# Two stage seams of a perceiver layer: one key buffer's ones first, row maxima in two parts, the first query projection among the norms

**Trace summary.** How to read it: one execution, slowest core, us unless ns; L and a number is a source line. 1 busy time by engine, 2 the same in 40 slices (tenths; PEclk the granted TensorE clock), 3 DMA queues, 4 the chain that set the end, 5 groups by cost and what they waited for, 6 DMA issues and landing times. The chain is left out here.

```text
span 1607.8 us, 23321 instructions
## 1 busy us (share of the span) xinstructions
PE 1506.4 (94%) x8494; PEld 846.6 (53%) x8494; DVE 1257.0 (78%) x1883; ACT 1040.8 (65%) x1342; POOL 409.7 (25%) x225
## 2 busy tenths in 40 slices
PE   6799999999999979999999999999998864899998
PEld 4466666666666533333333333333345631699996
DVE  5677776776777879999999999999875668477664
ACT  3366666666666778888888888888537841244441
POOL 5445545636555012304000300100005320100002
PEclk9899999999999989999999999999989986799999
DMA  4454444544544455455545454545146036299994
GB/s 183 157 190 152 165 176 136 179 164 151 195 146 144 131 151 132 117 146 161 153 112 151 111 126 114 123 113 130 31 67 134 2 121 253 100 324 351 361 343 137
DMA packets 119776, 254.55 MB, mean 158 GB/s; under 512 B 10152, under 2 KB 26536, under 8 KB 115184
## 3 DMA queue, kind: packets, MB, share of 16 engines
q1 hardware_dynamic: 117632, 248.35, 49.7%
q0 software_dynamic: 1408, 4.46, 0.9%
q10 hardware_dynamic: 624, 0.27, 0.1%
HBM read 182.26 MB, written 61.34 MB: 152 GB/s over the span
## 5 line engine op out<-in xcount | busy, mean ns | idle before, releaser
L748 ACT ACTIVATE att_pr<-att_sc 128x1024 f32<-128x1024 f32 x512 | 496.5, 1022 | 74.1 <-PE att_sc L665 74.1
L798 DVE TENSOR_TENSOR att_tot<-att_tot,att_pr 128x2048 f32<-128x2048 f32 x200 | 467.2, 2336 | 21.1 <-ACT att_pr L748 0.9
L491 DVE CUSTOM_DVE_ANT_0 ctx_size<-ctx_tot,ctx_size 128x512 f32<-128x512 f32 x512 | 333.1, 688 | 131.2 <-PE ctx_tot L411 127.8
L462 ACT ACTIVATE ctx_size<-ctx_dif 128x1024 f32<-128x1024 f32 x256 | 262.7, 1026 | 124.3 <-PE ctx_dif L411 124.3
L665 PE MATMUL att_sc<-g_stacks,att_kst 98*128 98x512 f32 x1024 | 308.9, 424 | 1.5 <-DVE g_stacks L589 1.5
L665 PEld LDWEIGHTS att_sc<-g_stacks,att_kst 98*128 98x128 f32 x1024 | 173.6, 189 | 236.0 <-ACT att_pr L748 210.6
L679 PE MATMUL att_o<-att_pr,att_val 128*32 128x512 f32 x2048 | 272.7, 604 | 2.0 <-issue 1.9
L411 PE MATMUL ctx_dif<-ctx_k_dif,f_q_hi 32*128 32x512 f32 x512 | 129.5, 500 | 9.3 <-DVE ctx_best L491 5.3
L411 PE MATMUL ctx_tot<-ctx_k_sum,f_q_hi 32*128 32x512 f32 x512 | 129.0, 499 | 0.0
L86 PE MATMUL f_proj<-f_wv_hi,g_stacks 128*128 128x512 f32 x320 | 119.8, 417 | 0.0
L86 PE MATMUL f_proj<-g_stacks,f_wk_hi 128*128 128x512 f32 x352 | 119.3, 420 | 0.3 <-DVE f_k_lo L206 0.3
(11 more groups left out here) (282 smaller groups left out, 2113.7 us busy)
## 6 DMA issues: line engine op xcount, KB each, us to landing
m_w<-in_W SPq DMA_DIRECT2D x30, 2048.0 KB, 10.7
att_kst<-keys_scratch SPq DMA_DIRECT2D x192, 256.0 KB, 3.9
f_raw<-in_ctx SPq DMA_DIRECT2D x32, 1024.0 KB, 6.0
keys_scratch<-f_k_hi SPq DMA_DIRECT2D x32, 512.0 KB, 2.8
keys_scratch<-f_k_lo SPq DMA_DIRECT2D x32, 512.0 KB, 3.2
values_scratch<-ctx_v SPq DMA_DIRECT2D x32, 512.0 KB, 3.3
att_val<-values_scratch SPq DMA_DIRECT2D x64, 256.0 KB, 2.7
rows_scratch<-mix_blank SPq DMA_DIRECT2D x1, 3840.0 KB, 23.8
```

What stands on the lines that cost most here:

```text
L462: act.activation(size[:, i % ABS, :], dif[:, :], ACT.Abs).then_inc(s_size, 1)
L491: dve.tensor_tensor_reduce(out=size[:, i % ABS, r * CH:(r + 1) * CH], in0=tot[i % 2][:, r * CH:(r + 1) * CH], in1=size[:, i % ABS, r * CH: ...
L748: act.activation(pr[:, T % SLOTS, 2 * s:2 * s + 2, :], sc[(2 * T + s) % PAIRS][:, :].rearrange("p (j q) -> p j q", j=2), ACT.Exp, scale=SC ...
L798: dve.tensor_tensor(tot[b % 2][:, :, :], so_far, pr[:, T % SLOTS, :, :], ALU.add).then_inc(s_add, 1)
```

**Starting point.**

- time, median of three runs: 1615.36 us (1612.66 to 1617.96)
- the profiled execution, time and span: 1609.56 us, span 1607.8 us
- busy share of the span: TensorE, VectorE, ScalarE: 94%, 78%, 65%
- shift writes of lines 771 and 772, four groups each, min/median/max: 174/176/1747 ns and 179/180/1664 ns
- last reduction of the maxima, line 498: starts at 566.06 us, 0.69 us
- table load ahead of the first exponential: starts at 574.41 us, 1.28 us
- granted clock 1154.6 to 1162.6, 1162.6 to 1172.1, 1172.1 to 1177.9, 1177.9 to 1219.4 us: 1.00, 0.69, 0.62, 1.00

**Reference program.**

```python
h = layernorm(x)
q, k, v = split(h @ Wq.T + bq), split(ctx @ Wk.T + bk), split(ctx @ Wv.T + bv)
x = x + merge(softmax(q @ k.T * scale) @ v) @ Wo.T + bo
h = layernorm(x)
Q, K, V = split(h @ W_Q.T), split(h @ W_K.T), split(h @ W_V.T)
Q, K = layernorm(Q) * qw + qb, layernorm(K) * kw + kb     # per head
...
```

**Patch.** In the first pass, the maxima of the first three groups of heads are reduced eight steps before the end, and those of the last group at the end. In the second pass, GpSimd writes the ones of key buffer 0, waits until the shift rows stand, and writes those of buffers 1 and 2 then; TensorE waits for each at the chunk that first uses it. ScalarE begins with a one-column exponential, which loads its table. At the end of the pass, TensorE projects query tile 0 between the second and the third turn, into bank `acc[0]`; the PSUM banks are now allocated once for both stages, and `self_projections` starts with tile 1.

```diff
--- before.py
+++ after.py
@@ -480,6 +480,12 @@
                         dve.tensor_tensor(k_dif[0][:, at, :], even, odd, ALU.subtract).then_inc(s_pair0, 1)
                         dve.tensor_tensor(k_sum[0][:, at, :], even, odd, ALU.add).then_inc(s_pair0, 1)
 
+            def row_maxima(heads, steps):
+                dve.wait_ge(s_max, 2 * steps)
+                dve.tensor_reduce(c.neg[:, heads, :].rearrange("p h t -> p (h t)"),
+                                  best[:, NT * heads.start:NT * heads.stop, :], AX.X, ALU.max).then_inc(s_best, 1)
+
+            LAST = STEPS - 2 * NT
             for o in range(4, FIRST):
                 low(o)
             for i in range(STEPS):
@@ -493,10 +499,10 @@
                                              op0=ALU.add, op1=ALU.max, accum_out=best[:, at, m:m + 1]).then_inc(s_max, 1)
                 for o in finished(i):
                     low(o)
-
-            dve.wait_ge(s_max, 2 * STEPS)
-            dve.tensor_reduce(c.neg[:, :, :].rearrange("p h t -> p (h t)"), best[:, :, :], AX.X, ALU.max).then_inc(s_best, 1)
-            dve.wait_ge(s_best, 1)
+                if i == LAST:
+                    row_maxima(slice(0, HG * (G - 1)), LAST)
+            row_maxima(slice(HG * (G - 1), H), STEPS)
+            dve.wait_ge(s_best, 2)
 
 
 
@@ -547,8 +553,7 @@
         tot = [sb(f"tot{b}", [P, HG, N]) for b in range(2)]
         rs = sb("rs", [P, N])
         whole = sb("whole", [P, N])
-        sc = [pb(f"sc{s}", [P, 2 * N]) for s in range(PAIRS)]
-        o, den = pb("o", [P, N]), pb("den", [P, N])
+        sc, o, den = c.sc, c.o, c.den
         k_in = [sem(f"k_in{b}") for b in range(CHUNKS)]
         v_in = [sem(f"v_in{b}") for b in range(CHUNKS)]
         s_ones, s_sc, s_exp, s_pv, s_add, s_sum, s_whole = (
@@ -563,12 +568,13 @@
         xh = pr[:, (TILES - 2) % SLOTS - 2, :, :]
         banks = [sc[(2 * TILES - n) % PAIRS][:, half * N:(half + 1) * N] for n in (3, 2, 1) for half in range(2)]
         acc, tp = banks[0:NT], banks[NT:] + [o[:, :], den[:, :]]
+        c.raw = acc + tp
         s_bo, bo_in = sem("bo"), sem("bo_in")
         s_mm, s_x, s_stats, s_rstd, s_var, s_std, s_h, s_tp, s_hT = (
             sem(n) for n in ("mm", "x", "stats", "rstd", "var", "std", "h", "tp", "hT"))
         block = stack.enter_context(nc.Block())
 
-        s_shift, s_turned = sem("shift"), sem("turned")
+        s_shift, s_turned, s_early = sem("shift"), sem("turned"), sem("early")
         shift = c.yT[:, 0, :].rearrange("p (t w) -> p t w", w=P)
         stage, s_stage = c.yT[:, 1, :], sem("stage")
         parts = shift.rearrange("p t (j w) -> p j t w", w=HD)
@@ -596,7 +602,10 @@
 
         @block.gpsimd
         def _(pool):
-            for b in range(CHUNKS):
+            pool.memset(f32(kst[0][MROW:MROW + 2, :, :]), 1.0).then_inc(s_ones, 1)
+            for half in range(2):
+                pool.wait_ge(s_row[half], HG // 2)
+            for b in range(1, CHUNKS):
                 pool.memset(f32(kst[b][MROW:MROW + 2, :, :]), 1.0).then_inc(s_ones, 1)
             pool.wait_ge(s_ones, CHUNKS)
             pool.wait_ge(bo_in, 16)
@@ -644,7 +653,7 @@
         def _(pe):
             pe.wait_ge(s_shift, 4)
             turn(pe, sc[0])
-            pe.wait_ge(s_ones, CHUNKS)
+            pe.wait_ge(s_ones, 1)
             for half in range(2):
                 pe.wait_ge(s_row[half], HG // 2)
 
@@ -654,6 +663,8 @@
                 m, at = T // KT, T % KT * P
                 if T % KT == 0 and s == 0:
                     pe.wait_ge(k_in[m % CHUNKS], 48 * (m // CHUNKS + 1))
+                    if 1 <= m < CHUNKS:
+                        pe.wait_ge(s_ones, m + 1)
                 if T % PER_G == 0 and s == 0 and T:
 
                     pe.wait_ge(s_row[0], HG // 2 + HG * (T // PER_G))
@@ -727,14 +738,27 @@
             pe.wait_ge(s_out, G)
             for t in range(NT):
                 residual(t, [G - 1]).then_inc(s_mm, 1)
-            for t in range(NT):
+            def turn_rows(t):
                 pe.wait_ge(s_h, t + 1)
                 for k in range(DC):
                     mm = pe.transpose(tp[t][:, k * P:(k + 1) * P], xh[:, t, k * P:(k + 1) * P], c.ident[:, :])
                 mm.then_inc(s_tp, 1)
 
+            turn_rows(0)
+            turn_rows(1)
+            pe.wait_ge(c.sq_in, 16)
+            pe.wait_ge(s_hT, 1)
+            pe.wait_ge(s_x, 1)
+            for k in range(DC):
+                mm = pe.matmul(acc[0], c.hT[:, k, 0:P], c.swqT[:, k, :], start=(k == 0), stop=(k == DC - 1))
+            mm.then_inc(s_early, 1)
+            for t in range(2, NT):
+                turn_rows(t)
+            pe.wait_ge(s_early, 2)
+
         @block.scalar
         def _(act):
+            act.activation(std[:, 0:1], c.ones[:, 0:1], ACT.Exp).then_inc(s_early, 1)
             act.wait_ge(s_turned, 1)
             for h in range(1, HG, 2):
                 take_row(act, h, sc[0], s_row[1])
@@ -926,7 +950,7 @@
         sq = sb("sq", [P, D])
         full = sb("full", [P, 2, G, P])
         hi, lo = c.own_hi, c.own_lo
-        raw = [pb(f"raw{n}", [P, D]) for n in range(TILES)]
+        raw = c.raw
         s_raw, s_total, s_mean, s_cen, s_sq, s_spread, s_var, s_std, s_rstd, s_nrm, s_tp, s_full, s_hi, s_lo, s_v, s_scaled = (
             sem(n) for n in ("raw", "total", "mean", "cen", "sq", "spread", "var", "std", "rstd", "nrm", "tp", "full", "hi",
                              "lo", "v", "scaled"))
@@ -966,7 +990,7 @@
                 mm.then_inc(s_tp, 1)
 
             pe.wait_ge(c.sq_in, 16)
-            for n in range(TILES):
+            for n in range(1, TILES):
                 if n == NT:
                     pe.wait_ge(c.sk_in, 16)
                 project(raw[n], c.swkT if n >= NT else c.swqT, n % NT).then_inc(s_raw, 1)
@@ -998,7 +1022,8 @@
                 dve.tensor_scalar(std[:, n % 2, :], spread[:, n % 2, :], 1.0 / HD, EPS, ALU.mult, ALU.add).then_inc(s_var, 1)
 
             def centre(n):
-                dve.wait_ge(s_raw, n + 1)
+                if n:
+                    dve.wait_ge(s_raw, n)
                 dve.tensor_reduce(total[:, n, :], heads(raw[n][:, :]), AX.X, ALU.add).then_inc(s_total, 1)
                 dve.wait_ge(s_total, n + 1)
                 dve.tensor_scalar(mean[:, n % 2, :], total[:, n, :], 1.0 / HD, None, ALU.mult).then_inc(s_mean, 1)
@@ -2047,6 +2072,10 @@
                 c.swqT, c.swkT, c.swvT = (sb(n, [P, DC, D]) for n in ("swqT", "swkT", "swvT"))
                 c.aff = sb("aff", [P, 4])
                 c.woT = sb("woT", [P, DC, D])
+                banks = ExitStack()
+                _, pb, _ = allocators(nc, banks, "b")
+                c.sc = [pb(f"sc{n}", [P, 2 * N]) for n in range(3)]
+                c.o, c.den = pb("o", [P, N]), pb("den", [P, N])
                 attend_context(nc, c)
                 c.skst = sb("skst", [STK + 2, H, N], F32R)
                 c.sval = sb("sval", [P, NT, D])
@@ -2055,6 +2084,7 @@
                 c.own_lo = [c.own_pr[:, n, :, :] for n in range(2)]
                 c.s_copy = [sem(f"copy{n}") for n in range(3)]
                 self_projections(nc, c)
+                banks.close()
                 self_attend(nc, c)
             with ExitStack() as ffn:
                 sb, pb, sem = allocators(nc, ffn, "m")
```

**Outcome.** Run time stayed within half a per cent, down by 0.4%.

The kernel after takes 1608.87 us, median of five runs (1605.24 to 1610.35), against 1615.36 us (1609.81 to 1617.96) in the runs beside it: a ratio of 0.996, 95% interval 0.9943 to 0.9978, so 6.5 us less, with 3.6 to 9.2 us in the interval. The profiled execution took 1605.24 us, span 1603.5 us. Runs of one kernel spread over 5 to 11 us, and much of that is the first pass, on which the change hardly acts: the block boundary behind it, which GpSimd's first clearing marks, fell between 568.15 and 573.39 us in the eight profiles of this study.

The account below looks back on a forecast made before the run. Bound: short serial chains at two seams, where the next stage's first TensorE work waits; long loops unchanged. Gains of 1.5 + 2.0 = 3.5 us (0.2%) give 1611.8 us, 1607.8 to 1615.4 in 8 cases of 10.

Parts of the forecast that it names:

- the first seam: Start of the second pass: first scores wait on the shift behind GpSimd's clearings; one clearing ahead instead of three gains 1.5 us.
- the second seam: Pass end: projecting query tile 0 right behind the second turn starts the second projection near 1175.8, not 1177.84; gain 2.0 us.
- the moved projection: Between second and third turn: tile 0's projection again takes some 5.6 us, 1167.8 to 1173.4, the clock already being low.
- the two turns behind it: Behind the moved projection: the last two turns take about 1.2 us, then the copy 0.6 and the seam 0.5 us.
- The 0.2 us for the row copies: Start of the second pass: the two row copies of 1.41 us should lose another 0.2 us.
- the cap that was named: Start of the second pass: the first chunk's keys, still landing near 573, cap the gain, taken as 1.5 us.
- The shorter last reduction: End of the first pass: VectorE's final maximum, about 0.5 us shorter, gives nothing; SyncE's wait for the last store ends later.
- the table load: Start of the second pass: already covered, since the first exponential waited 0.23 us longer for its scores.
- The rival: Second seam: projection wholly at low clock, 6.8 us, and a later clock drop; 1617.7 us if the first seam gives nothing.

**Why the prediction held in its sum and missed in its terms.**

The forecast was 1611.8 us, 3.5 us less, from 1.5 us at the first seam (the start of the second pass, where the softmax shift that VectorE writes now stands behind one of GpSimd's clearings of the key buffers and not behind all three) and 2.0 us at the second (the norms at the end of the pass, where TensorE projects query tile 0 between the second and the third turn, its transposes of the normed row tiles). Measured: 1608.87 us, 6.5 us less (3.6 to 9.2). The main cause is the second seam: with the early projection alone, and everything ahead of it as before, the kernel took 1610.58 us, 4.2 us less (ratio 0.9974, 0.9961 to 0.9987).

- **The step that failed: the moved projection should again take some 5.6 us, because the clock is already low behind the second turn, which made the gain 2.0 us.** In three profiles of kernels with the early projection in place of the head's it took 3.60, 5.29 and 4.93 us, and VectorE's centring of the second tile, the mark from which the next stage runs evenly, came 4.93, 3.24 and 3.25 us earlier. The clock is not low there by rule. At this seam, seven of the profiled kernels run the same instructions up to the second turn; the turn was at full clock (0.66 us) in two and slow (1.06 to 1.12 us) in five. And once the projection runs between the turns, the last two turns and the next stage's first projection follow at full clock: 0.60 us a turn where it was 1.12 and 1.06, in all three. Even where the clock fell, the projection ended 12.4 us behind the first residual add, where the forecast put it at 13.35, and the two turns behind it took 0.9 us and not 1.2; that is the difference between 2.0 and 3.24 us.
- **What the early projection does to the clock.** In the kernel before, the granted clock was 0.50 from 6.3 to 16.4 us behind the first residual add. With the early projection it stayed at 1.00 in one profile, and in the other two it was 0.50 only from 7.6 to 10.9 and from 6.8 to 10.1 us.
- **What the gain of the second seam is made of.** There are two shares. One is the clock's: with products that nobody reads in TensorE's idle stretches, and everything in the old order, the clock stayed at 1.00, the head's projection (the first work of the next stage) went from 5.67 to 3.5 us, and the kernel gained 2.3 us (0.5 to 3.9; 2.79 in its profile). The other is the projection's own time, taken off the head and hidden in a gap in which TensorE waited for VectorE's norms: with the clock at 1.00 in both, the second centring came 18.64 us behind the first residual add with the unread products and 16.50 us with the moved projection, 2.14 us earlier. Where the clock fell inside the moved projection, only 0.45 us of that was left, so the sizes of the two shares change from run to run. Where the projection goes matters in the times: behind the fourth turn instead, with the gap left empty, the kernel took 1615.76 us, ratio 1.0005 (0.9992 to 1.0018). Projected both early and at the head, it took 1615.38 us: what the clock gave back (2.2 us), the later turns and copies took (2.33 us).
- **The first seam was over-sized.** GpSimd's clearing did hold the shift writes: with one clearing ahead, 1.66 us became 0.18, and the shift stood 1.5 us earlier, as forecast. The 0.2 us for the row copies didn't come: 1.40 against 1.41 us. And the cap that was named, the landing of the first keys, bit. It was read too early, near 573 us: in the kernel before, the last of the first chunk's three key transfers was issued at 569.2 us and took 4.8 us to land, so it landed at 574.0, only 0.7 us ahead of the first scores. In the kernel after, the keys landed 5.2 us behind the boundary between the passes, where they had taken 5.7; the rows stood 0.5 us before the keys, and the first scores came 1.08 us earlier, 0.87 and 0.84 in two more profiles. In the time, the first seam alone was 1613.27 us, 0.6 us less (3.1 less to 1.8 more): no gain that can be told from none.
- **What was covered in the traces, as forecast.** The shorter last reduction, since the block boundary between the two passes falls 3.5 us behind the last value store's issue in either case; and the table load, since the first exponential waits for its scores. The times neither show nor exclude that these two give nothing: without them the kernel after took 1608.96 us, a gain of 3.1 us (1.1 to 5.2) over the kernel before beside it.
- **The rival, a projection wholly at the low clock that makes the kernel slower,** did not come in these three profiles: the slowest took 5.29 us, where 6.8 us had been reckoned, and the clock stayed up across the boundary to the next stage each time.

Forecast terms too large by about half a microsecond and too small by one to three so met, by luck, in a sum inside the range. The forecast gain of 3.5 us lies just below the measured interval, and of the three outcomes that were given chances, the one that came, faster by over 0.3%, had 0.33. The Trainium skill, "TensorE: Matmul & The Clock Gate", section "What's actually happening", says that one and the same kernel shows a different count of slow products from run to run; the trace agrees, with the second turn fast in two profiles and slow in five behind the same instructions. The Trainium skill, "SBUF — State Buffer", section "Who interferes with whom", says that VectorE's copies can need the port pair that GpSimd holds, and then wait for its whole instruction; the trace agrees, with a shift copy of 1.75 us under the clearings and 0.18 us without.

Open: the two seams apart give 4.2 and 0.6 us, together 4.8 us, against 6.5 us measured at once; and without table load and split the gain was 3.1 us (1.1 to 5.2). All these intervals overlap, and the profiles put the parts at 4.1 to 6.0 us; the size is not known better than that.

**What to carry to other kernels.**

Look at the granted clock at every seam: here a chain of short matrix work with waits between cost twice, once in idle time and once in the clock of what followed, and useful work from the next stage put between its links paid on both counts. Put it into the gap: just ahead of the boundary it gave nothing that the times showed. One profile is no rule for the clock: the same instructions met it high in two profiles and low in five. When a wait is shortened, first see which one ends next: here the keys' landing, 0.7 us ahead of the scores in the kernel before, capped a step that was sized at 1.5 us.

**What the runs showed of the hardware.**

- Products without a reader, put into TensorE's idle stretches, made the kernel 2.3 us faster (0.5 to 3.9); with them its clock stayed at 2.4 GHz. In the kernel before, its longest idle stretch between the last residual and the head's projection was only 1.8 us, and the clock still fell to 1.2 GHz, behind one turn of 0.66 us. TensorE's work there was turns alone; no run shows whether turns hold the clock as other products do.
- The time at which the clock rises at the start of the second pass moves by itself: with the first scores at 574.70 and 574.69 us, the granted clock from 580 to 585 us was 1.00 in the kernel before and 0.84 after, and the second pass took 1.04 us longer. With the first seam as before it was as long in another profile (586.42 us, where the kernel after took 586.39), and with the new first seam as short in another (585.22 us, before 585.35).
- A copy of 128 by 16 elements on VectorE took 1.75 us while GpSimd cleared two partitions of a buffer, ten times its 0.18 us with no clearing beside it.
